# A recommendation tower: dense products of the last tile moved ahead, and unused matmuls in two waits of TensorE

**Profile.** How to read it: one execution, slowest core, us unless ns; L and a number is a source line. 1 busy time by engine, 2 the same in 40 slices (tenths; PEclk the granted TensorE clock), 3 DMA queues, 4 the chain that set the end, 5 groups by cost and what they waited for, 6 DMA issues and landing times.

```text
span 377.7 us, 10474 instructions
## 1 busy us (share of the span) xinstructions
PE 347.0 (92%) x4312; PEld 332.9 (88%) x4312; DVE 224.4 (59%) x705; ACT 152.3 (40%) x228; POOL 261.9 (69%) x279
## 2 busy tenths in 40 slices
PE   4999599999999999889999989989998989996966
PEld 3898598999999999889989989979998989985956
DVE  4799776765756575465756576564755565722212
ACT  1354664445443625345343625344443523331200
POOL 5777877777777777777777777777777777776000
PEclk9999699999999999999999999999999999998788
DMA  6996957546454563555454453555554453424120
GB/s 183 317 285 138 249 107 143 102 118 113 113 104 113 110 127 85 117 115 115 116 107 113 100 122 86 112 118 110 122 103 103 101 117 78 95 70 93 26 47 1
DMA packets 75835, 44.33 MB, mean 117 GB/s; under 512 B 53182, under 2 KB 69678, under 8 KB 75789
## 3 DMA queue, kind: packets, MB, share of 16 engines
q1 hardware_dynamic: 65438, 25.55, 31.8%
q0 software_dynamic: 8704, 17.84, 19.5%
q10 hardware_dynamic: 1646, 0.29, 0.4%
HBM read 37.89 MB, written 5.76 MB: 116 GB/s over the span
## 4 chain that ended last, share of the span: by engine, by line
PE 58%; POOL 16%; DMA 15%; issue 6%; ACT 2%; SPq 1%; DVE 1%; ACTq 0%; DVEq 0%
POOL rows L370 16%; DMA rows<-in_tbl,ids 11%; PE product L608 11%; PE chosen_ps L577 10%; PE chosen_ps L579 10%; PE layer_ps L630 8%; PE turned L590 7%; PE layer_ps L636 5%; PE chosen_ps L574 4%; PE layer_ps L625 3%; DMA pairs<-gram_dram 2%; PE layer_ps L641 1%; DMA gram_dram<-gram 1%; SPq L288 1%; ACT table_hi L462 1%
## 5 line engine op out<-in xcount | busy, mean ns | idle before, releaser
L370 POOL DMA_INDIRECT rows<-in_tbl,ids x272 | 261.1, 960 | 84.7 <-issue 76.0
L391 DVE TENSOR_SCALAR onehot<-ids_spread,row_of 128x256 fp32r<-128x256 int32 x576 | 179.7, 379 | 22.9 <-PE chosen_ps L579 17.4
L577 PE MATMUL chosen_ps<-onehot,table_hi 128*128 128x256 f32 x536 | 140.4, 298 | 0.1
L579 PE MATMUL chosen_ps<-onehot,table_lo 128*128 128x256 f32 x536 | 132.3, 283 | 0.0
L579 PEld LDWEIGHTS chosen_ps<-onehot,table_lo 128*128 128x128 f32 x536 | 102.6, 191 | 0.1
L577 PEld LDWEIGHTS chosen_ps<-onehot,table_hi 128*128 128x128 f32 x536 | 102.1, 191 | 0.4 <-DVE onehot L391 0.3
L475 ACT COPY eT<-turned 128x512 f32<-128x512 f32 (+1 forms) x80 | 51.3, 642 | 79.6 <-PE turned L590 76.8
L506 ACT COPY gram<-product 118x416 f32<-118x416 f32 x58 | 50.2, 913 | 59.7 <-PE product L608 54.1
L420 DVE TENSOR_SCALAR h1T<-layer_ps,b 128x128 f32<-128x128 f32 x64 | 22.5, 351 | 76.7 <-PE layer_ps L630 76.7
L487 ACT COPY eT<-chosen_ps 128x256 f32<-128x256 f32 x72 | 46.0, 639 | 53.4 <-PE chosen_ps L579 40.9
L608 PE MATMUL product<-eT 128*54 128x52 f32 x2048 | 61.0, 220 | 4.6 <-ACT eT L495 4.1
(11 more groups left out here) (22 smaller groups left out, 78.3 us busy)
## 6 DMA issues: line engine op xcount, KB each, us to landing
ids_spread<-in_ids_rows SPq DMA_DIRECT2D x72, 128.0 KB
gram_dram<-gram SPq DMA_DIRECT2D x62, 87.8 KB
rows<-in_tbl,ids POOLq DMA_INDIRECT x272, 3.6
eT<-in_tbl SPq DMA_DIRECT2D x6, 512.0 KB, 6.8
pairs<-gram_dram SPq DMA_DIRECT2D x31, 58.5 KB
gram<-in_tbl SPq DMA_DIRECT2D x3, 512.0 KB, 8.0
xT<-in_xT SPq DMA_DIRECT2D x8, 128.0 KB, 5.1
w1p<-in_W_top SPq DMA_DIRECT2D x1, 702.0 KB
```

What stands on the lines that cost most here:

```text
L370: nc.gpsimd.indirect_dma_start(out=rows[:, at % ROWS_RING, :], out_offset=None, in_=tables[TABLE_OF[f]], in_offset=bass.IndirectOffsetOnAx ...
L391: made = nc.vector.tensor_scalar(onehot[:, at % PARTS_RING, j, :], ids_spread[:, i % IDS_RING, :], row_of[:, c:c + 1], None, ALU.is_equal)
L577: nc.tensor.matmul(chosen_ps[i % 2][:, 0:UNIT], table_hi[:, k, c, :], hot, start=(c == 0), stop=False)
L579: last = nc.tensor.matmul(chosen_ps[i % 2][:, 0:UNIT], table_lo[:, k, c, :], hot, start=False, stop=(c == CELLS - 1))
```

**Old kernel.**

| What | Before |
| --- | --- |
| Time, median of 3 runs (lowest to highest) | 378.31 us (377.07 to 379.86) |
| The profiled execution's own time | 379.46 us |
| Its span | 377.7 us |
| TensorE matmul busy | 347.0 us (92%) |
| GpSimd busy | 261.9 us (69%) |
| VectorE / ScalarE busy | 224.4 us (59%) / 152.3 us (40%) |
| One copy of a batch of products on ScalarE, mean | 913 ns |
| Granted TensorE clock, mean over the span | 0.973 |

**Reference program.**

```python
e = stack([tbl_f[ids[:, f]] for f in range(26)], axis=1)          # 2048 x 26 x 128
sd = einsum('bfd,bd->bf', e, x)                                   # x: dense features, 2048 x 128
ss = einsum('bfd,bgd->bfg', e, e)
z = concatenate([x, sd, ss[:, iu, ju]], axis=1)                   # iu < ju
h = concatenate([z, x], axis=1)
h = maximum(h @ W_top1 + b_top1, 0.0)                             # 607 -> 512
h = maximum(h @ W_top2 + b_top2, 0.0)                             # 512 -> 256
y = h @ W_top3                                                    # 256 -> 1
```

**Modification.** The first-layer pieces of tile 15 get four different PSUM banks: the two of `chosen_ps`, which are free by then, and the two of `layer_ps`. The dense products of its pieces 0 and 1 are issued in the turn of tile 14 (`s == TILES - 1`), after the layers of tile 13 and before the last rows of tile 15 are turned; two matmuls of 256 columns, whose result nobody reads, follow them. The dense products of pieces 2 and 3 are issued after the layers of tile 14, and four such unused matmuls follow them, ahead of the wait for the `pairs` of tile 15.

```diff
--- before.py
+++ after.py
@@ -80,6 +80,8 @@
 
 L1, L2 = 4, 2
 PIECES = L1 + L2 + 1
+
+ROWS_TURNS, PAIRS_TURNS = 2, 4
 
 SHARED_FROM = 13
 
@@ -241,6 +243,10 @@
         layer_out = sem("layer_out")
         out_done = sem("out_done")
         WEIGHTS = 7
+
+        def bank_of(job, p):
+
+            return chosen_ps[p] if job == TILES - 1 and p < 2 else layer_ps[(PIECES * job + p) % 2]
 
         def copier(T, m):
 
@@ -411,7 +417,7 @@
 
             def layer(job, p):
                 first = job % 2 * P
-                bank = layer_ps[(PIECES * job + p) % 2]
+                bank = bank_of(job, p)
                 if job == 0 and p == 0:
 
                     dve.wait_ge(w1d_ready, 1)
@@ -612,18 +618,30 @@
                                                 start=True, stop=True, tile_position=(0, half * HALF))
                 last.then_inc(products_ready, 1)
 
+            def dense_part(job, p):
+                nc.tensor.matmul(bank_of(job, p)[:, 0:P], w1d[:, p * P:(p + 1) * P],
+                                 xT[:, job // 2 % X_RING, job % 2 * P:job % 2 * P + P],
+                                 start=True, stop=False)
+
+            def keep_warm(T, n):
+
+                for who in range(2):
+                    pe.wait_ge(products_out[who], copied(who, T, BATCHES - 1))
+                for _ in range(n):
+                    nc.tensor.matmul(product[0][:, 0:N2], ident[:, :], w2[:, 0, :], start=True, stop=True)
+
             def layer(job, p):
                 u, first = job // 2, job % 2 * P
                 j = PIECES * job + p
-                bank = layer_ps[j % 2]
-                if j >= 2:
+                bank, ahead = bank_of(job, p), job == TILES - 1 and p < L1
+                if j >= 2 and not ahead:
                     pe.wait_ge(layer_out, j - 1)
                 if p < L1:
                     if j == 0:
                         pe.wait_ge(w_in, 16 * WEIGHTS)
                         pe.wait_ge(w1d_ready, 1)
-                    nc.tensor.matmul(bank[:, 0:P], w1d[:, p * P:(p + 1) * P],
-                                     xT[:, u % X_RING, first:first + P], start=True, stop=False)
+                    if not ahead:
+                        dense_part(job, p)
                     if p == 0:
                         pe.wait_ge(pairs_in[job % 4], 16 * len(LOADS) * (job // 4 + 1))
                     for c in range(CHUNKS):
@@ -663,6 +681,14 @@
                         select(u, range(cells_before(u, w), cells_before(u, w + 1)))
                     for job, p in PIECE_AT.get((s, m), []):
                         layer(job, p)
+                    if s == TILES - 1 and m == 4:
+                        for p in range(2):
+                            dense_part(TILES - 1, p)
+                        keep_warm(TILES - 2, ROWS_TURNS)
+            for p in range(2, L1):
+                pe.wait_ge(layer_out, PIECES * (TILES - 1) + p - 3)
+                dense_part(TILES - 1, p)
+            keep_warm(TILES - 1, PAIRS_TURNS)
             for p in range(PIECES):
                 layer(TILES - 1, p)
```

**Estimate beforehand.** One serial path was taken to bound the kernel's end: last rows, tile 15's products, DRAM and back, its layers. Savings of 1.5 and 3.65 us add to 5.15 us, a little taken off: 373.4 us, between 371.8 and 376.0.

**After the run.** The kernel now needs 1.3% less time.

| What | Before | After |
| --- | --- | --- |
| Time, median (lowest to highest), 4 runs each | 378.68 us (377.07 to 379.86) | 373.82 us (372.64 to 374.63) |
| Ratio, 95% interval | | 0.9868 (0.9832 to 0.9905) |
| The profiled execution's own time, its span | 379.46 us, 377.7 us | 374.63 us, 372.8 us |
| Granted clock, mean over the span | 0.973 | 0.994 |

The kernel became 4.86 us faster by the medians, 1.3%. The profiled execution after is the longest of its four. The granted clock is a share, the column PEclk in the busy time by stretch: in stretches of 1 us of the six profiles it is 1.00 at most, which is called full here, and 0.50 at least.

The account below looks back on a forecast made before the run.

Parts of the forecast that it names:

- The products of tile 15 would save 1.5 us of the 1.85 us: Behind the wait for the last rows: 128 products take 5.33 us, 3.48 us at full clock; 1.5 us counted as saved.
- That saving lies on the path: End of the kernel: the savings in products and first-layer pieces both lie on the serial path and add to 5.15 us.
- The first-layer pieces would save 3.65 us: Behind the wait for tile 15's pairs: four pieces fall from 6.35 to 2.7 us, 0.66 by dense products, 3.0 by clock.
- the clock's term: First-layer pieces of tile 15: the part of the 3.65 us saving due to running at full clock, 3.0 us.
- The added work fits into the idle time: TensorE's two waits: added matmuls take 1.3 us of 1.44 before the rows, 2.2 of about 2.7 before the pairs.
- A little taken off because the clock might still fall within the products: Tile 15's products: an unsized deduction from 5.15 us, as short gaps remain around the last rows and the clock may fall.
- The strongest way to the other side: Both waits: clock falls anyway, half-speed unused matmuls delay rows 0.7 us, layers 1.2 us; about 379 us, no separate chance given.

**Why the prediction was right.**

The forecast was 373.4 us, between 371.8 and 376.0; the time is 373.82 us, and 4.86 us were saved by the medians, 378.68 us before.

**The main cause is TensorE's clock.** In the kernel before, TensorE idled 1.44 us before the last rows of tile 15 and 2.41 us before its pairs (the products that come back from DRAM for the first layer), and behind each of these waits the trace shows a granted clock of 0.50, in the products (350 to 354 us) and in the first layer of the last tile (365 to 371 us). With the change it shows 1.00 in both (350 to 355 and 364 to 368 us). The number that shows the cause: with the dense products moved ahead, the four banks kept and only the unused matmuls left out, the clock fell behind both waits and the kernel took 377.48 us; with them it took 373.82 us, so by these medians 3.66 us hang on matmuls whose result nobody reads. The two times come from separate series, but each series ran the kernel before as well, and the intervals of their ratios to it do not meet: 0.9959 to 1.0023 without the unused matmuls, 0.9832 to 0.9905 with them. In the other direction, the unused matmuls alone, without the dense products ahead, gave 375.39 us, against 378.66 us before on that chip.

The mean granted clock stands on record for every execution, not only the profiled ones, and it parts the kernels in the same way: 0.994 to 0.995 in all four with the whole change, 0.968 to 0.986 in the 21 of the kernel before, 0.964 to 0.986 in the ten without the unused matmuls. It also holds a fall early in the kernel, which no change here touches (0.83 to 0.91 between 40 and 60 us in the six profiles), so it is not a measure of the last tile alone.

The stretches nearly add up to the end. They are taken from the chain of waits of one profiled execution each, the times are medians (products: from the first product to the next matmul; pieces: from the first product with the pairs to the last of the four pieces):

| Kernel | Products, us | Pieces, us | Sum, less than before | Median time, less than before |
| --- | --- | --- | --- | --- |
| Before | 5.32 | 6.35 | | |
| The whole change | 3.88 | 2.96 | 4.83 | 4.86 |
| No unused matmuls | 4.99 | 5.47 | 1.21 | 1.18 |
| Unused matmuls in the first wait only | 3.89 | 4.56 | 3.22 | 3.43 |
| Unused matmuls in the second wait only | 5.46 | 2.96 | 3.25 | 3.51 |
| Unused matmuls, dense products not ahead | 3.89 | 3.63 | 4.15 | 3.27 |

Four of the five sums lie within 0.3 us of the median's gain; the last is 0.9 us above it. That the row without unused matmuls fits to 0.03 us is chance: its ratio, 0.9991, stands for 0.3 us, and its interval includes no gain at all.

Point by point:

- *The products of tile 15 would save 1.5 us of the 1.85 us that the clock alone gives, since at full clock a batch must wait for a copy.* Right: 1.44 us, and the 0.23 us wait for the copy stands in the timeline. The times in the earlier trace rows that this and the next forecast start from do stand at a clock of 1.00 in the trace before (337 to 340 and 358 to 359 us).
- *That saving lies on the path.* Right: between the last product and the arrival of the pairs lie 10.14 us before (355.39 to 365.53) and 9.98 us after (354.12 to 364.10), and 9.98 to 10.14 us in all six profiles. The copy, the store and the load back together took nearly the same time in each, so what ends earlier ahead of them ends earlier behind them. With unused matmuls in the first wait only the kernel took 375.23 us, 2.25 us less than with none in either, and the intervals of these two ratios do not meet.
- *The first-layer pieces would save 3.65 us, 0.66 us by the dense products and 3.0 us by the clock.* The mechanism is right, the size a little high: 3.39 us. The dense products are worth 3.63 - 2.96 = 0.67 us, as forecast; the clock's term is what was too large, 6.35 - 3.63 = 2.72 us. I had taken four pieces at the steady pace, 2.7 us. The first matmuls behind the wait are slower even at a clock of 1.00: the first twelve records take 1.60 us and the next twelve 1.35 us. Why is not shown.
- *The added work fits into the idle time.* Right, but with nothing to spare. Before the pairs, the last unused matmul ends at 364.03 and the pairs come at 364.10; with only the second wait filled 0.27 us were left. Before the last rows, two dense products and two unused matmuls took 1.56 us (345.52 to 347.08), where I had said 1.3 us of 1.44; the rows landed later than that here.
- *A little taken off because the clock might still fall within the products.* Not needed: the profile shows 1.00 up to the end of the layers (340 to 371 us). That the total came out so near is in part luck: what was taken off for a fall that did not come made up for the clock's term, which was too large.
- *The strongest way to the other side, that the clock falls all the same and the unused matmuls stand in the way at half speed (379 us), did not happen*; none of the four runs after, 372.64 to 374.63 us, was near it.

What stays open is the exact worth in time of the dense products ahead once the clock is held: 0.67 us by the traces, 1.6 us by the medians (375.39 us with the unused matmuls alone, 373.82 us with the whole change). The intervals of the two ratios, 0.9888 to 0.9947 and 0.9832 to 0.9905, overlap, so the runs don't tell these apart. Other numbers of unused matmuls were not run, so whether fewer would do, and what too many cost, stays open too.

**What to carry to other kernels.**

At the end of a kernel, where one serial path of transfer and compute is left, look at the granted clock behind each wait of TensorE and not only at the wait: here two waits of 1.44 and 2.41 us cost about 4 us in slower matmuls behind them (1.44 us in the products and 2.72 us in the first layer, an estimate from the traces). Matmuls into a free bank, here two and four of them, which just fit the waits, took 4.15 us off the two stretches of the trace by themselves, where the next work was on the path. Real work moved into the wait was worth its own time besides, 0.67 us by the traces, but the dense products alone, two in each wait, did not hold the clock (0.50 behind both). Judge each wait by itself: holding the clock at 1.00 in the first did not save it in the second, 0.50 from 364 to 366 us.

**What was not expected of the hardware.**

The length of the wait just before a matmul did not by itself say whether the clock falls. In the kernel before, it fell to 0.50 behind a wait of 1.44 us. With the change, TensorE idled 1.47 us before the last rows and another 0.93 us before the products, and the clock stayed at 1.00. One thing that differed is what TensorE had done ahead of it: from 345 to 347 us it was busy for 1.92 us with the change and for 0.80 us before. Whether that is the reason, these two traces do not show.

The dense products alone did not save the clock behind the first wait, and when it fell was not the same each time. Without any unused matmuls it fell in the stretch from 349 to 350 us (0.71 there, 0.50 in the next), when the products were already running, and they took 4.99 us instead of 5.32 us. With unused matmuls in the second wait only, the kernel issues the same instructions up to there, and the clock fell while TensorE waited (0.90 from 346 to 347 us, 0.50 in the next); the products took 5.46 us. So the 4.99 us cannot be put down to the dense products.

GpSimd's last row request starts at 346.50 us in the profile of the kernel before and between 345.44 and 345.90 us in the other five, with the same code ahead of it. So up to 1 us of difference between two executions comes from before the stretch that was changed. That is as large as the effects that stay open above.
